# A graph layer on one core: FFN units loaded from ScalarE's queue, rows normalised in one pass, source one-hots built tile by tile

### What is the reference?

```python
xn = _layernorm(x)
# graph attention: per edge a score, softmax over the edges of a destination, sum of z[src]
z = einsum('ni,hif->nhf', xn, W);  el, er = (z * a_l).sum(-1), (z * a_r).sum(-1)
e = leaky_relu(el[src] + er[dst], 0.2);  alpha = softmax of e over the edges with one dst
gnn = segment_sum(alpha[:, :, None] * z[src], dst)
# linear attention: q, k = elu(.) + 1, v from xn @ w_qkv;  (q @ (k.T v)) / (q @ sum k) @ w_o
x = x + gnn + mix
# FFN: weights to -1, 0, 1 by half of their mean magnitude, inputs to 8 bits by their largest magnitude
x = x + (q_input @ q_weight.T) * w_scale * i_scale + bias     # of _layernorm(x)
```

### What does the change do?

- FFN units: SP no longer loads the FFN units of the first pass beyond the first two; it goes through the weight units in its loop from the second quad on. ScalarE issues the load of unit u + 2 itself, once its reading of unit u is over.
- Rows: DVE multiplies the negative mean by the inverse root (a fifth small operation), and ScalarE writes a row tile in one pass with scale and bias. ScalarE's order is now root(0), root(1), then for each tile its pass, the root of the tile after next and the split; the first four weight units come behind the third split and not the first.
- Sort: scan and row totals go behind the row stage on DVE (`row_sums`), and PE sums the totals behind the second step of the first projection and not ahead of the transposes. The unit columns go behind the routes; PE reads them one step later.
- One-hots: the tables for routes and destinations interleave two tiles and not four (`TWO`). A source one-hot is made tile by tile, by a comparison of a plain row of numbers (`flat_iota`) with one f32 value of slot_s per partition, and a tile's 209 columns lie side by side.
- The sum of abs_sum goes ahead of the first take_z; in the second loop PE waits for each copied count bank by itself.

```diff
-            for k in range(KT - 1):
-                sp.wait_ge(w_ready, k + 1)
-                sp.dma_start(w_raw[:, k % QUAD, :], weights[QUAD + k]).then_inc(raw_in[k % QUAD], 16)
-                for s in range(2):
-                    sp.wait_ge(f_abs, 2 * k + s + 1)
-                    sp.dma_start(f_raw[:, s, :], ffn_weights[2 * k + 2 + s]).then_inc(f_in[s], 16)
...
-            with sp.Fori(KT // QUAD + 1, QA) as q:
+            with sp.Fori(1, QA) as q:
                 load_quad(q)
...
-                act.activation(rows[:, t % 2, :], x_sb[:, t, :], ACT.Identity, bias=ln[:, t, 7:8]).then_inc(row_mid, 1)
-                act.wait_ge(row_mid, t + 1)
-                act.wait_ge(ln_r, 4 * (t + 1))
-                act.activation(rows[:, t % 2, :], rows[:, t % 2, :], ACT.Identity, scale=ln[:, t, 6:7])\
+                act.wait_ge(ln_r, 5 * (t + 1))
+                act.activation(rows[:, t % 2, :], x_sb[:, t, :], ACT.Identity, bias=ln[:, t, 8:9], scale=ln[:, t, 6:7])\
                    .then_inc(row_ready, 1)
...
+                if u + 2 < NU:
+                    act.wait_ge(f_abs, u + 1)
+                    act.dma_start(f_raw[:, u % 2, :], ffn_weights[u + 2]).then_inc(f_in[u % 2], 16)
...
-                dve.tensor_tensor(onehot_s[slot][:, :g], counted(SPART), of(slot_s, SPART), ALU.is_equal).then_inc(oh_ready, 1)
+                for j in range(TWO * g):
+                    e = BATCH * i + j
+                    last = dve.tensor_scalar(onehot_s[slot][:, j, :], flat_iota[:, :SPART], slot_s[:, e:e + 1], None, ALU.is_equal)
+                last.then_inc(oh_ready, 1)
...
                 for i in range(4):
-                    rstd_step(i, ln[:, t, :], ln_r, 4 * t)
+                    rstd_step(i, ln[:, t, :], ln_r, 5 * t)
+                dve.wait_ge(ln_r, 5 * t + 4)
+                dve.tensor_tensor(ln[:, t, 8:9], ln[:, t, 7:8], ln[:, t, 6:7], ALU.mult).then_inc(ln_r, 1)
...
+            row_sums()
             codes()
             places()
-            unit_columns()
...
             for i in range(NROUTE):
                 route_onehots(i)
+            unit_columns()
             decode()
...
-            take_z(0)
             dve.wait_ge(f_abs, NU)
             dve.reduce_sum(abs_sum[:, NU:NU + 1], abs_sum[:, :NU], axis=AX.X).then_inc(fscale, 1)
+            take_z(0)
...
                     elif k == 0:
                         pe.wait_ge(bank_free, (ci - 1) * NT + (nt + 1))
+                        if not isinstance(ci, int):
+                            pe.wait_ge(count_out, nt + 1)
...
+                if k == 1:
+                    pe.wait_ge(masks, 1)
+                    pe.matmul(ps[:P, 7, :NB], below[:], row_tot[:], start=True, stop=True)
+                    pe.matmul(ps[:P, 7, NB:2 * NB], ones_h[:], row_tot[:], start=True, stop=True).then_inc(totals, 1)
```

More of the change, by code:

```diff
@@ L111, in gps_layer @@
         slot_d = at("slot_d", [128, TILES], f16, HOME + 3008)
-        slot_s = at("slot_s", [128, TILES], f16, HOME + 3232)
+        slot_s = at("slot_s", [128, TILES], f32, HOME + 3232)
         OH_AT = [AREA + 40960 + 5376 * i for i in range(3)] + [CNT + 5376 * i for i in range(3)] + [GAT + 4224]
-        onehot_d = [at(f"onehot_d{i}", [128, 2, P, 4], f16, o) for i, o in enumerate(OH_AT)]
-        onehot_s = [at(f"onehot_s{i}", [128, 2, SPART, 4], f16, o + 2016) for i, o in enumerate(OH_AT)]
+        onehot_d = [at(f"onehot_d{i}", [128, BG, P, TWO], f16, o) for i, o in enumerate(OH_AT)]
+        onehot_s = [at(f"onehot_s{i}", [128, BATCH, SPART], f16, o + 2016) for i, o in enumerate(OH_AT)]
         wo_hi = at("wo_hi", [128, KT, D], f32r, AREA)
@@ L403, in abs_of @@
                                accum_out=abs_sum[:, u:u + 1]).then_inc(f_abs, 1)
-            row(0)
-            row(1)
+                if u + 2 < NU:
+                    act.wait_ge(f_abs, u + 1)
+                    act.dma_start(f_raw[:, u % 2, :], ffn_weights[u + 2]).then_inc(f_in[u % 2], 16)
+            root(0)
+            root(1)
             for t in range(NT):
+                row(t)
+                if t + 2 < NT:
+                    root(t + 2)
                 split_rows(t)
-                if t == 0:
+                if t == 2:
                     for s in range(QUAD):
@@ L730, in count_onehots @@
             def count_onehots(i):
-                slot, g = i % OHSLOTS, min(BATCH, TILES - BATCH * i) // 4
+                slot, g = i % OHSLOTS, min(BATCH, TILES - BATCH * i) // TWO
                 if i >= OHSLOTS:
@@ L774, in _ @@
             root(1)
+            statistics(3)
             split_lo(0)
-            for t in range(1, NT):
-                if t + 2 < NT:
-                    statistics(t + 2)
-                if t + 1 < NT:
-                    root(t + 1)
-                split_lo(t)
+            root(2)
+            statistics(4)
+            split_lo(1)
+            root(3)
+            split_lo(2)
+            root(4)
+            split_lo(3)
+            split_lo(4)
+            row_sums()
             codes()
             places()
-            unit_columns()
             dve.wait_ge(row_t, 2 * NT)
@@ L1163, in _ @@
             keep_clock(6)
-            pe.wait_ge(consts, 7)
-            pe.wait_ge(masks, 1)
-            pe.matmul(ps[:P, 7, :NB], below[:], row_tot[:], start=True, stop=True)
-            pe.matmul(ps[:P, 7, NB:2 * NB], ones_h[:], row_tot[:], start=True, stop=True).then_inc(totals, 1)
+            pe.wait_ge(consts, 8)
             for t in range(NT):
@@ L1215, in _ @@
             for u in range(UNITS):
-                if u % ULOAD == 0 and u // ULOAD >= KT:
+                if u % ULOAD == 0 and u // ULOAD >= KT - 1:
                     unit_at += load_units(u // ULOAD)
@@ L1220, in _ @@
                         pe.wait_ge(oh_ready, 2 * (i // BATCH) + 2)
-                    slot, g, t = i // BATCH % OHSLOTS, i % BATCH // 4, i % 4
-                    last = pe.matmul(flat[:, ds(unit_at[u], SPART)], onehot_d[slot][:, g, :, t], onehot_s[slot][:, g, :, t],
+                    slot, g, t = i // BATCH % OHSLOTS, i % BATCH // TWO, i % TWO
+                    last = pe.matmul(flat[:, ds(unit_at[u], SPART)], onehot_d[slot][:, g, :, t], onehot_s[slot][:, i % BATCH, :],
                                      start=False, stop=False)
```

45 lines of the change are left out of this document (24 added, 21 removed).

### What did one profiled run look like?

The page is one execution under the profiler, slowest core; times in us unless marked ns, Lnnn a source line. Parts: engine busy times, 40 slices in busy tenths (PEclk is TensorE's granted clock), DMA queues, the critical chain, the costliest instruction groups (busy, mean ns, idle before and its releaser), DMA issues.

```text
span 476.7 us, 7532 instructions
## 1 busy us (share of the span) xinstructions
PE 428.1 (90%) x2498; PEld 365.5 (77%) x2498; DVE 329.5 (69%) x835; ACT 182.7 (38%) x320; POOL 128.3 (27%) x98
## 2 busy tenths in 40 slices
PE   2359993997979999989999999999999999999896
PEld 1247882875978888777888877799999988888664
DVE  7769970799881677997145789834655648798873
ACT  1772324513122447444334744443442222111161
POOL 4301212531002322222222221226777200023300
PEclk9999995997998999999999999999999999999999
DMA  8802445321000221111123111124665001120024
GB/s 213 249 0 67 133 133 160 102 70 43 23 0 23 66 62 51 44 46 34 34 49 83 44 44 44 44 76 146 181 197 176 23 0 45 45 88 0 1 87 130
DMA packets 19206, 36.46 MB, mean 76 GB/s; under 512 B 2593, under 2 KB 2843, under 8 KB 19054
## 3 DMA queue, kind: packets, MB, share of 16 engines
q1 hardware_dynamic: 19179, 36.11, 25.5%
HBM read 33.54 MB, written 2.56 MB: 76 GB/s over the span
## 4 chain that ended last, share of the span: by engine, by line
PE 62%; issue 16%; DVE 13%; ACT 3%; POOL 3%; DMA 2%; DVEq 0%; POOLq 0%; ACTq 0%; SPq 0%
PE ps L1126 15%; PE ps L1127 15%; PE ps L1128 15%; PE ps L1222 4%; PE ps L1411 4%; DVE junk L801 3%; POOL w_lo L345 2%; PE ps L1243 2%; PE ps L1298 2%; DMA w_raw<-in_weights 2%; DVE exp_a L889 2%; DVE score L870 2%; DVE k_sb L859 1%; PE ps L1281 1%; ACT k_sb L470 1%
## 5 line engine op out<-in xcount | busy, mean ns | idle before, releaser
L345 POOL TENSOR_TENSOR w_lo<-w_raw,w_hi 128x512 fp32r<-128x512 f32 x52 | 73.0, 1407 | 239.0 <-ACT w_hi L378 239.0
L1126 PE MATMUL ps<-w_hi,act_hi 128*125 128x512 f32 x240 | 101.0, 421 | 10.8 <-ACT tmp L438 8.3
L1127 PE MATMUL ps<-w_lo,act_hi 128*125 128x512 f32 x240 | 97.9, 408 | 0.0
L1128 PE MATMUL ps<-w_hi,act_lo 128*125 128x512 f32 x240 | 97.4, 406 | 0.0
L378 ACT ACTIVATE w_hi<-w_raw 128x512 fp32r<-128x512 f32 x52 | 32.5, 631 | 91.4 <-PE ps L1128 63.9
L1126 PEld LDWEIGHTS ps<-w_hi,act_hi 128*125 128x125 f32 x240 | 46.8, 195 | 21.7 <-POOL w_lo L345 8.5
L1128 PEld LDWEIGHTS ps<-w_hi,act_lo 128*125 128x125 f32 x240 | 46.5, 194 | 12.1
L1127 PEld LDWEIGHTS ps<-w_lo,act_hi 128*125 128x125 f32 x240 | 46.7, 195 | 10.3
L1126 PE MATMUL ps<-act_hi,w_hi 128*128 128x312 f32 (+1 forms) x128 | 39.7, 310 | 0.0
L1127 PE MATMUL ps<-act_lo,w_hi 128*128 128x312 f32 (+1 forms) x128 | 39.1, 306 | 0.0
L1128 PE MATMUL ps<-act_hi,w_lo 128*128 128x312 f32 (+1 forms) x128 | 39.1, 306 | 0.0
(11 more groups left out here) (193 smaller groups left out, 876.2 us busy)
## 6 DMA issues: line engine op xcount, KB each, us to landing
w_raw<-in_weights SPq DMA_DIRECT2D x80, 256.0 KB, 2.7
f_raw<-in_ffn_weights SPq DMA_DIRECT2D x32, 256.0 KB, 2.8
x_sb<-in_x SPq DMA_DIRECT2D x5, 448.0 KB
out<-x_sb SPq DMA_DIRECT2D x9, 224.0 KB
alr<-in_a_lr SPq DMA_DIRECT2D x1, 896.0 KB
bias_sb<-in_bias SPq DMA_DIRECT2D x1, 448.0 KB
x_sb<-in_x SPq DMA_DIRECT2D x5, 52.0 KB
out<-x_sb SPq DMA_DIRECT2D x9, 26.0 KB
```

What stands on the lines that cost most here:

```text
L345: pool.tensor_tensor(w_lo[:, s, :], w_raw[:, s, :], w_hi[:, s, :].bitcast(f32), ALU.subtract).then_inc(w_ready, 1)
L1126: pe.matmul(dst, a[0], b[0], start=first, stop=False)
L1127: pe.matmul(dst, a[0], b[1], start=False, stop=False)
L1128: return pe.matmul(dst, a[1], b[0], start=False, stop=last)
```

### How fast was the old version?

| | us |
|---|---|
| runs | 481.97, 481.43, 479.50 (median 481.43) |
| profiled execution | 478.53, of which the trace's span is 476.7 |
| busy: PE, PEld, DVE, ACT, POOL | 428.1, 365.5, 329.5, 182.7, 128.3 |

### What was expected?

VectorE's queue was taken to bound decode to diagonals, TensorE the stretch from the counts to the end. Counts 15.4 earlier plus 1.8 less waiting gave 17.2 off 478.5, 461.3; forecast 462, range 454 to 475.

### Faster or slower?

The kernel now needs 2.7% less time.

The changed kernel took 466.56 us (median of 4 runs, 466.25 to 469.48) against 480.47 for the kernel before on the same chip (4 runs): a ratio of 0.9725, 95% interval 0.967 to 0.978, so 13.9 us faster. The forecast was 462.0, its range 454 to 475. The profiled execution has a span of 464.4, against 476.7: 12.3 less where the sum had said 17.2.

What follows compares the result with a forecast made beforehand.

Steps and rivals of the forecast that it cites:

- the sum: Whole kernel: counts copied 15.4 earlier plus 1.8 less waiting for the copied banks, 17.2 us saved.
- up to the decode: Front part, from first product to VectorE's decode: decode moves from 86.33 to 72.8, 13.5 earlier.
- decode to diagonals: VectorE's stretch with seven one-hot batches: 30.75 before, plus 7 x 0.58 for the new source one-hots.
- PE's wait for the copied counts: TensorE behind the counts: waits for the first copied bank, not five; of 2.5 some 0.7 stay, saving 1.8.
- the loads stay in step: Rival, front part: ScalarE's own loads keep the old step of some 5.8, decode at 82.6, time 471; 8%.
- The scalar's price: Source one-hots on VectorE: a per-partition scalar raises the fixed part from 0.07 to 0.13, so 0.19 each.
- Pairs at one element a cycle: Rival, routes and destination one-hots: VectorE's two-source comparisons slow down, 21.3 more, time 483 to 485; 7%.
- places 7.2, ten routes 20.9: VectorE's queue between the totals and the decode, durations taken from the earlier trace with its pauses.
- the smaller iotas: Index tables with two tiles interleaved, not four: priced at nothing, the same elements in the same operations.
- 2.7 for a slow restart: TensorE's count matmuls after some ten us of waiting for the scales: a slow clock costs 2.7.

Runs made afterwards that it cites:

- with a constant: Changed kernel with a constant in place of the per-partition scalar in each source one-hot, so other columns are marked; one execution, 457.0 us.
- the run with earlier scales: Changed kernel with VectorE's three small scale instructions moved from behind the seventh one-hot batch to right behind the first take_z; 463.9 us.
- the runs in pairs: Changed kernel with source one-hots also interleaving two tiles, built by one two-source comparison a batch; 458.2 us.
- filled gaps: Changed kernel with four matmuls of zeros behind each of TensorE's count batches eight to thirteen; 465.3 us.
- the run in fours: Changed kernel with the one-hots of before: sources, destinations and routes interleave four tiles, one two-source comparison each; 468.5 us.

### Why was the prediction right, and where it was off?

The time lies near the upper end of the forecast's own range of 456 to 467. The order of the causes and the rates came as forecast; the pauses up to the decode, a wait for a slot and the end of the counts did not.

| step | forecast | measured |
|---|---|---|
| first product | 31.2 | 31.76 |
| totals reach DVE | 40.5 | 40.22 |
| places; routes; unit columns | 7.2; 20.9; 4.1 | 8.5; 23.1; 3.0 |
| PE's last routes; decode | 72.9; 72.8 | 72.6; 74.91 |
| decode to diagonals | 34.85 | 35.22 |
| one-hot of a source, from one to the next | 0.19 | 0.18 |
| diagonals to the next batch | 1.5 | 3.2 |
| last one-hot built | 122.8 | 126.8 |
| count matmul, from one to the next | 0.11 | 0.10 |
| counts copied | 124.4 | 128.73 |
| PE's wait for the copied counts | 0.7 | 0.70 |

**The order of the causes was right.** SP's order was the largest part (7.0 undone), the rows the second (4.1), the one-hots a trade (2.0). The rival "the loads stay in step" had no ground left once the loads were put back: the loss was a queue standing behind a wait, 41.1 us in 14 waits. Its sentence from the Trainium skill (Trainium Kernel Development and Optimization, Key Constraints) may hold for the bandwidth; for this kernel the run with the loads in SP's queue decides otherwise, by 7.0.

**The rates were right.** The scalar's price came from the earlier trace rows, larger tiles, and held at 209 elements (0.06). The Trainium skill's 58 cycles an instruction (VectorE: DVE Perf Modes, the TRN2 errata) had made a batch of eight an estimated 0.92; with a constant they take 1.08, with the scalar 1.55, so it is not far off for the first and lacks the second. "Pairs at one element a cycle" is excluded: 0.69, 0.60 and 0.61 for a route's three operations, as in fours.

**The step that was mis-sized is the one up to the decode**: "places 7.2, ten routes 20.9", taken with the pauses that they had. The decode came 2.1 later, by DVE; PE's last routes were done at 72.6, as forecast. One place operation and five of the routes lasted 1.1 longer than the others, each beside one of these on GpSimd:

```profile
40.92 1.29 POOL L340 TENSOR_TENSOR w_lo<-w_raw,w_hi 128x512 fp32r<-128x512 f32 x1 [2.19 <-ACT w_hi L373]
...
48.88 1.71 POOL L340 TENSOR_TENSOR w_lo<-w_raw,w_hi 128x512 fp32r<-128x512 f32 x1 [2.16 <-ACT w_hi L373]
53.56 1.65 POOL L340 TENSOR_TENSOR w_lo<-w_raw,w_hi 128x512 fp32r<-128x512 f32 x1 [2.98 <-ACT w_hi L373]
```

PE's steps got shorter, so more of GpSimd's subtractions fell into the routes (three pauses before, five now); the pause that the unit columns had before is gone (3.0 for 4.1). The Trainium skill (SBUF — State Buffer, Who interferes with whom) says that a DVE instruction with two SBUF inputs contends with a GpSimd instruction that reads SBUF; the 1.70 against 0.60 agrees. GpSimd also held DVE at the kernel's start: an instruction of 0.2 took 2.33 beside the IOTA of count_iota (1.79 before), so the statistics started at 7.41 and not 7.00. The forecast had priced the smaller iotas at nothing.

**Two terms were missing.** Behind the diagonals DVE waits 1.67 for a free slot, since PE, which waits for the scales, has not counted a batch yet; the run with earlier scales shows it, by 1.68. The trace of the kernel before had this wait already, and the sum passed over it (waits of the first 150 us, before):

```profile
DVE onehot_d L742 <- PE ps L1222: 1.9, 1, 1.9
```

The other is the end of the counts. The sum let PE end them, at 124.3 against 122.8 for DVE's last one-hot, with 2.7 for a slow restart in front. Little of the 2.7 was seen: by the sum's terms the first 72 matmuls would take 72 x 0.11 + 2.7 = 10.6, and they took 7.15. So PE caught up, and DVE's last batch ended the counts. Then came what the sum had at almost nothing, 1.9 from DVE's last one-hot to the copies. DVE's 122.8 and this 1.9 would have made 124.7, so that the sum still got near 124.4 there is luck: one term too much, one too few. Behind the copies the restart is slow, at a granted clock of 0.57, and costs 1.75 against the runs in pairs and with filled gaps. Before, PE counted without a gap but stood 2.5 for the copies and restarted slowly too (9.5 from 142.27 to 151.79, now 8.8), so this did not worsen the result; it was a gain left lying.

The account for the counts copied, against the forecast: decode +2.1, to the diagonals +0.4, slot +1.7, batches and closing matmuls +0.1: 4.3. In spans the sum is 4.9 too high (17.2 against 12.3); the other 0.6 lies behind the restart, which itself came 12.9 earlier.

### What carries over to other kernels?

Before pricing a stretch by an engine's busy rows, ask what the other engines will do beside it once they are faster: here GpSimd's work moved into VectorE's stretch and paused it. When a layout is changed for one engine's sake, look for the smallest step that already serves it; pairs gave TensorE its full rate and kept VectorE's single instruction, some 8 us better than columns side by side built one by one. Look in the trace of before for small idle times that the change leaves in place: the wait for a slot stood there. And where an engine waits in small gaps, read the first rows after the gaps too; here they cost 1.75, though not by the gaps alone.

### What did the hardware show that was not expected?

- TensorE's moving side: 209 f16 columns at a step of 8 bytes 0.19 apart, at 4 bytes 0.10 and side by side 0.10. The Trainium skill (SBUF — State Buffer, Door 1: The DMA port swizzle, the note on cachelines) says that two hits in a line of 16 bytes suffice for the full rate; at 8 bytes, two to a line, the run in fours shows half, and the measurement decides. In fours the weights step 8 bytes too, but the pace follows the moving columns: in the kernel before, the routes (128 columns of weights, 108 moving) were 0.10 apart, the counts (125 and 209) 0.19.
- GpSimd's IOTA with an inner run of two took longer than one with an inner run of four and twice the elements (1.87 for 836, before):

```profile
3.62 2.40 POOL L331 IOTA count_iota<- 128x418 f16 x1
5.99 0.31 POOL L333 IOTA flat_iota<- 128x210 f16 x1
```

- A scalar read per partition adds 0.06 to a VectorE instruction of 0.12 for 209 elements; for 512 f32 shows 0.07.
